# Score blocks that add key differences to the banks, and another order in the projection bank

### What does this kernel compute?

```python
def _attn(x, ctx, Wq, Wk, Wv, Wo, bo):          # layers 1 to 3, self-attention: ctx is x, normalised
    q = (x @ Wq).reshape(b, n, HEADS, DHEAD)
    k = (ctx @ Wk).reshape(b, m, HEADS, DHEAD)
    v = (ctx @ Wv).reshape(b, m, HEADS, DHEAD)
    sim = jnp.einsum('bihd,bjhd->bhij', q, k) * DHEAD ** (-0.5)
    attn = jax.nn.softmax(sim, axis=-1)
    out = jnp.einsum('bhij,bjhd->bihd', attn, v).reshape(b, n, INNER)
    return out @ Wo + bo
```

### Which lines change?

From the second score block of a couple on, the banks aren't started anew. Block s adds the product of the queries with the difference of the keys of block s and block s - 1 to what the banks hold, so that the row maxima are added in the first block only. The differences are split into a high part (KD) and a low part (written where the keys' low part stood): ScalarE copies the keys twice, VectorE subtracts the shifted copy, ScalarE rounds the difference, and GpSimd subtracts to get the low part. In the projection bank the values of the next couple now come ahead of the queries of the one after it. The third maxima (t = 3) and their row_max come ahead of the score block 2, and on GpSimd the sum of the first two exponentials comes ahead of the normalising. Outside the loop, xhat is half as large, the second half of it is written after the first layer-0 projections, and the matmuls that fill waiting time read ones in fp32r in place of zeros in bf16. The diff, cut to the loop:

```diff
...
@@ -133,8 +131,12 @@
 
         QK = sb("QK", [128, RING, 4, T], f32r)
         QHI, QLO, KHI, KLO = range(4)
+        KD = sb("KD", [128, 2, T - 128], f32r)
+        K_step = sb("K_step", [128, 2, T - 128])
+        flat_K_step = K_step.rearrange("p r k -> p (r k)")
         QM = sb("QM", [128, 2, T], f32r)
         ones_r = sb("ones_r", [128, 128], f32r)
+        ones_row = ones_r[0:1, :].bitcast(f32)
         ones_c = sb("ones_c", [128, D])
         sel = sb("sel", [128, TB])
         mcol = sb("mcol", [128, 2, D])
...
@@ -579,6 +582,12 @@
                     ins = pool.tensor_tensor(Psum[:, :, :], Psum[:, :, :], Pt[:, c % 2, s, :, :], ALU.add)
                     ins.then_inc(p_part if s == 2 else p_sum, 1)
 
+            def key_steps_lo(c):
+
+                pool.wait_ge(kd_hi, c + 1)
+                pool.tensor_tensor(QK[:, c % RING, KLO, 128:T], K_step[:, c % 2, :], KD[:, c % 2, :].bitcast(f32),
+                                   ALU.subtract).then_inc(kd_lo, 1)
+
             def normalise(c):
                 pool.wait_ge(o_copied, c + 1)
                 pool.wait_ge(l_spread, c + 1)
...
@@ -622,10 +630,12 @@
                 for i in range(PAIRS):
                     c, n = g * PAIRS + i, i * PLACES
                     fill.upto(n + 0.5)
+                    fill.upto(n + 1)
+                    key_sum(c, 1)
                     if c >= 1:
                         normalise(c - 1)
-                    fill.upto(n + 1)
-                    key_sum(c, 1)
+                    if c + 1 < COUPLES:
+                        key_steps_lo(c + 1)
                     fill.upto(n + 2)
                     if c < COUPLES - 1:
                         key_sum(c, 2)
...
@@ -881,7 +893,14 @@
 
             def k_out(c):
                 act.wait_ge(k_ready, c + 1)
+                if c >= 2:
+                    act.wait_ge(kd_lo, c - 1)
+                act.activation(K_step[:, c % 2, :], ps[:, X_BANK, 0:T - 128], ACT.Copy)
                 act.activation(QK[:, c % RING, KHI, :], ps[:, X_BANK, :], ACT.Copy).then_inc(k_hi, 1)
+
+            def key_steps_hi(c):
+                act.wait_ge(k_cut, c + 1)
+                act.activation(KD[:, c % 2, :], K_step[:, c % 2, :], ACT.Copy).then_inc(kd_hi, 1)
 
             def q_out(c):
                 act.wait_ge(q_ready, c + 1)
...
@@ -948,15 +969,17 @@
                         k_out(c + 2)
                     fill.upto(n)
                     exps(c, 1)
+                    if c + 1 < COUPLES:
+                        key_steps_hi(c + 1)
                     if c >= 1:
                         sums_out(c - 1)
                     fill.upto(n + 1)
+                    if c + 1 < COUPLES:
+                        v_out(c + 1)
+                    exps(c, 2)
                     if c + 2 < COUPLES:
                         q_out(c + 2)
-                    exps(c, 2)
                     fill.upto(n + 2)
-                    if c + 1 < COUPLES:
-                        v_out(c + 1)
                     exps(c, 3)
                     fill.upto(n + 3)
                     if b == 1 and l + 1 < LOOP_LAYERS:
...
@@ -1258,8 +1281,9 @@
 
             def k_rest(c):
                 dve.wait_ge(k_hi, c + 1)
-                dve.tensor_tensor(QK[:, c % RING, KLO, :], ps[:, X_BANK, :], QK[:, c % RING, KHI, :].bitcast(f32),
-                                  ALU.subtract).then_inc(k_lo, 1)
+                dve.tensor_tensor(QK[:, c % RING, KLO, 0:128], ps[:, X_BANK, 0:128],
+                                  QK[:, c % RING, KHI, 0:128].bitcast(f32), ALU.subtract)
+                dve.tensor_tensor(K_step[:, c % 2, :], ps[:, X_BANK, 128:T], K_step[:, c % 2, :], ALU.subtract).then_inc(k_cut, 1)
 
             def q_rest(c):
                 dve.wait_ge(q_hi, c + 1)
...
@@ -1371,13 +1395,12 @@
                     if c >= 1:
                         inverse_sums(c - 1)
                     fill.upto(n + 1)
+                    if c + 1 < COUPLES:
+                        maxima(c + 1, 3)
+                        build_maxima(c + 1)
                     if c + 2 < COUPLES:
                         q_rest(c + 2)
-                    if c + 1 < COUPLES:
-                        maxima(c + 1, 3)
                     fill.upto(n + 2)
-                    if c + 1 < COUPLES:
-                        build_maxima(c + 1)
                     fill.upto(n + 2.5)
                     if c + 2 < COUPLES:
                         maxima(c + 2, 0)
...
@@ -1870,22 +1893,26 @@
                 pe.wait_ge(ln_lo, g + 1)
                 if c == 1:
                     pe.wait_ge(q_lo, 1)
-                elif c >= 2:
-                    pe.wait_ge(v_done, c - 1)
+                elif c == 2:
+                    pe.wait_ge(v_done, 1)
+                elif c >= 3:
+                    pe.wait_ge(q_lo, c)
                 project(c, 1).then_inc(k_ready, 1)
 
             def q_proj(c):
-                pe.wait_ge(k_lo, c + 1)
-                if c >= 3:
-                    pe.wait_ge(l_turned, c - 2)
+                pe.wait_ge(k_cut, c + 1)
+                if c >= 2:
+                    pe.wait_ge(v_done, c)
                 project(c, 0).then_inc(q_ready, 1)
 
             def values(c):
                 g, i = c // PAIRS, c % PAIRS
                 l, b = layer_of(g), batch_of(g)
                 pe.wait_ge(wvo_loaded, 16 * (l + 1))
-                if c + 1 < COUPLES:
-                    pe.wait_ge(q_lo, c + 2)
+                if c == 0:
+                    pe.wait_ge(q_lo, 2)
+                elif c == 1:
+                    pe.wait_ge(k_cut, 3)
                 else:
                     pe.wait_ge(l_turned, c - 1)
                 for t in range(TB):
...
@@ -1914,20 +1941,26 @@
 
             def scores(c, s):
                 if s == 0:
-                    pe.wait_ge(k_lo, c + 1)
+                    pe.wait_ge(k_cut, c + 1)
                     pe.wait_ge(q_lo, c + 1)
                     pe.wait_ge(m_built, c + 1)
                 if c + s >= 1:
                     pe.wait_ge(s_exp, 4 * c + s)
+                if s == 1:
+                    pe.wait_ge(kd_lo, c + 1)
                 q = QK[:, c % RING, :, :]
-                keys = slice(s * 128, (s + 1) * 128)
-                for n, (k_part, q_part) in enumerate(((KHI, QHI), (KHI, QLO), (KLO, QHI))):
+                low = q[:, KLO, s * 128:(s + 1) * 128]
+                high = q[:, KHI, 0:128] if s == 0 else KD[:, c % 2, (s - 1) * 128:s * 128]
+                for n, (k_part, q_part) in enumerate(((high, QHI), (high, QLO), (low, QHI))):
                     for e in range(2):
                         own = slice(D * e, D * e + D)
-                        pe.matmul(ps[:, S0 + e, :], q[own, k_part, keys], q[own, q_part, :], start=n == 0, stop=False)
-                for e in range(2):
-                    own = slice(D * e, D * e + D)
-                    mm = pe.matmul(ps[:, S0 + e, :], ones_r[own, :], QM[own, c % 2, :], start=False, stop=True)
+                        mm = pe.matmul(ps[:, S0 + e, :], k_part[own, :], q[own, q_part, :], start=n + s == 0,
+                                       stop=n == 2 and s > 0, skip_group_check=True)
+                if s == 0:
+                    for e in range(2):
+                        own = slice(D * e, D * e + D)
+                        mm = pe.matmul(ps[:, S0 + e, :], ones_r[own, :], QM[own, c % 2, :], start=False, stop=True,
+                                       skip_group_check=True)
                 mm.then_inc(s_ready, 1)
 
             def weighted(c, s):
...
@@ -1946,9 +1979,13 @@
             def denominators(c):
                 pe.wait_ge(p_sum, c + 1)
                 if c + 3 < COUPLES:
-                    pe.wait_ge(k_lo, c + 4)
+                    pe.wait_ge(k_cut, c + 4)
+                elif c + 3 == COUPLES:
+                    pe.wait_ge(q_lo, COUPLES)
+                elif c + 2 == COUPLES:
+                    pe.wait_ge(v_done, COUPLES)
                 else:
-                    pe.wait_ge(v_done, min(c + 2, COUPLES))
+                    pe.wait_ge(l_turned, COUPLES - 1)
                 if c == COUPLES - 1:
                     pe.wait_ge(p_late, 1)
                 parts = (Psum,) if c < COUPLES - 1 else (Psum, Psum_last)
...
@@ -2064,15 +2101,15 @@
                         denominators(c - 1)
                         weighted(c - 1, 3)
                     fill.upto(n + 1)
+                    if c + 1 < COUPLES:
+                        values(c + 1)
+                        row_max(c + 1, 3)
+                    scores(c, 2)
                     if c + 2 < COUPLES:
                         q_proj(c + 2)
-                    scores(c, 2)
                     if c + 1 < COUPLES:
-                        row_max(c + 1, 3)
+                        turn_max(c + 1)
                     fill.upto(n + 2)
-                    if c + 1 < COUPLES:
-                        values(c + 1)
-                        turn_max(c + 1)
                     scores(c, 3)
```

(61 more changed lines are left out.)

### What did one profiled run look like?

One profiled execution on the slowest core, in us unless ns is written; L12 is line 12 of the kernel. 1 busy time (PEld: TensorE's weight loads), 2 busy tenths in 40 slices (PEclk: granted clock), 3 DMA queues, 4 the chain that ended last, 5 costly groups with the idle time before them and its releaser, 6 DMA issues.

```text
span 1090.0 us, 16394 instructions
## 1 busy us (share of the span) xinstructions
PE 1029.0 (94%) x6308; PEld 588.8 (54%) x6308; DVE 671.2 (62%) x1402; ACT 550.1 (50%) x782; POOL 566.3 (52%) x476
## 2 busy tenths in 40 slices
PE   8899988899999999999999999999999999999978
PEld 3554554445565555555546655454554566555535
DVE  3865651667555675666765667666676655856452
ACT  3465545345564556544565545654356554554323
POOL 5323333256564756566565647567474656563521
PEclk9999999899999999999999999999999999999999
DMA  3230101000012000011001200000000000000000
GB/s 88 69 112 25 54 1 39 2 1 1 19 50 69 1 1 2 1 39 40 1 1 37 69 1 2 1 1 2 1 1 2 29 1 1 1 1 10 1 1 10
DMA packets 14077, 21.34 MB, mean 20 GB/s; under 512 B 1840, under 2 KB 11664, under 8 KB 13328
## 3 DMA queue, kind: packets, MB, share of 16 engines
q1 hardware_dynamic: 12848, 19.77, 6.1%
q10 hardware_dynamic: 1056, 0.52, 0.2%
q0 software_dynamic: 96, 0.00, 0.0%
HBM read 17.67 MB, written 0.52 MB: 17 GB/s over the span
## 4 chain that ended last, share of the span: by engine, by line
PE 74%; DVE 11%; ACT 7%; issue 4%; POOL 4%; DMA 0%; SPq 0%; POOLq 0%; DVEq 0%; ACTq 0%
PE ps L1941 14%; PE ps L1927 12%; PE ps L1892 3%; PE ps L1601 3%; PE ps L1906 3%; PE ps L1930 3%; PE ps L1863 2%; PE ps L1958 2%; PE ps L1677 2%; ACT xhat L652 2%; PE ps L1738 2%; PE ps L1701 2%; PE ps L1658 2%; PE ps L1469 2%; PE ps L1705 2%
## 5 line engine op out<-in xcount | busy, mean ns | idle before, releaser
L1271 DVE TENSOR_REDUCE mcol<-ps 128x2 f32<-128x1024 f32 x192 | 233.9, 1218 | 148.5 <-PE ps L1906 147.5
L899 ACT ACTIVATE room<-ps 128x1024 f32<-128x1024 f32 x192 | 196.6, 1024 | 189.2 <-PE ps L1930 188.9
L579 POOL TENSOR_TENSOR Psum<-Psum,room 128x1024 f32<-128x1024 f32 x94 | 222.8, 2370 | 18.9 <-ACT room L899 9.6
L1941 PE MATMUL ps<-room,V 128*64 128x512 f32 x768 | 196.3, 611 | 0.0
L1927 PE MATMUL ps<-QK 64*128 64x512 f32 x1152 | 185.8, 427 | 2.2 <-ACT room L899 2.2
L587 POOL TENSOR_TENSOR room<-O_l,spread 128x512 f32<-128x512 f32 x47 | 60.1, 1278 | 237.6 <-issue 178.3
L1927 PEld LDWEIGHTS ps<-QK 64*128 64x128 f32 x1152 | 93.8, 185 | 80.2 <-issue 57.6
L575 POOL TENSOR_TENSOR Psum<-room 128x1024 f32<-128x1024 f32 x48 | 113.8, 2371 | 21.3 <-ACT room L899 21.3
L1941 PEld LDWEIGHTS ps<-room,V 128*64 128x64 f32 x768 | 42.3, 135 | 76.2 <-issue 75.1
L1906 PE MATMUL ps<-QK 64*128 64x512 f32 x384 | 78.1, 400 | 4.7 <-DVE QM L1275 4.1
L1288 DVE RECIPROCAL Lc<-O_l 32x8 f32<-32x8 f32 x384 | 74.8, 195 | 12.1
(11 more groups left out here) (239 smaller groups left out, 1711.5 us busy)
## 6 DMA issues: line engine op xcount, KB each, us to landing
wraw<-in_w_attn SPq DMA_DIRECT2D x3, 1024.0 KB, 6.1
wx<-in_w_cross SPq DMA_DIRECT2D x3, 1024.0 KB, 7.4
room<-in_w_attn SPq DMA_DIRECT2D x3, 1024.0 KB, 5.9
wc<-in_w_ctx SPq DMA_DIRECT2D x3, 768.0 KB, 5.3
wf<-in_w_ff SPq DMA_DIRECT2D x3, 768.0 KB, 5.8
QK<-hTl SPq DMA_DIRECT2D x32, 64.0 KB, 2.0
wqk<-in_w_qk SPq DMA_DIRECT2D x8, 129.0 KB, 2.2
wf<-in_w SPq DMA_DIRECT2D x1, 768.0 KB, 7.4
```

What stands on the lines that cost most here:

```text
L579: ins = pool.tensor_tensor(Psum[:, :, :], Psum[:, :, :], Pt[:, c % 2, s, :, :], ALU.add)
L899: act.activation(Pt[:, c % 2, s, :, :], ps[:, S0:S0 + 2, :], ACT.Exp, scale=SCALE).then_inc(s_exp, 1)
L1271: dve.tensor_reduce(mcol[:, :, t], ps[:, M0:M0 + 2, :], X, ALU.max, negate=True).then_inc(d_max, 1)
L1941: mm = pe.matmul(ps[own, O_BANK, :], V[:, c % 2, s, own], Pt[:, c % 2, s, e, :], start=s == 0, stop=s == TB - 1)
```

### What were the times without the change?

| | |
|---|---|
| median of three runs | 1094.5 us |
| the profiled execution, time / span | 1091.77 / 1090.0 us |
| mean granted TensorE clock | 0.989 |
| busy: TensorE, VectorE, GpSimd, ScalarE | 1029.0, 671.2, 566.3, 550.1 us |
| chain that ended last: TensorE, VectorE, ScalarE, GpSimd | 74%, 11%, 7%, 4% |

### What happened to the run time?

New time over old: 0.9864, so faster.

The changed kernel takes 1076.78 us (median of four runs, 1075.69 to 1079.5) against 1092.29 us before (1088.84 to 1094.68). The ratio is 0.9864, with a 95% interval of 0.9841 to 0.9887: faster by 1.4%, or 15 us. The time lies near the upper end of the forecast range of 1045 to 1080 us, and the gain is a little under half of the 32 us that were forecast. The profiled execution took 1075.69 us, its span is 1073.9 us and the granted clock 0.989.

The account below looks back on a forecast made before the run. The prediction took TensorE to set the attention loop's time. From 1094.5 us it took 34 us for matmuls leaving and 8 us for the values' shorter wait, and added 10 us for waits: 1062 us, range 1045 to 1080.

Parts of the forecast that it names:

- What bounds the kernel: In the attention loop TensorE, busy 117.94 of 120 us, sets the time, so what leaves its stream should leave the time.
- all waits that come back: Between third and fourth score blocks, a projection and short transpose face the exponential's 1.02 us: 0.2 us a couple, 10 us.
- The size of the matmuls: Row-maximum matmuls behind the later score blocks leave TensorE's stream: 144 pairs at 0.235 us, 34 us saved.
- The order: Values wait for the older keys' remainder, not the queries' low part (13.0 us in all): 8 us won.
- The added work: Per couple two ScalarE copies, a GpSimd subtraction, a split VectorE subtraction; fits, engines being busy 62, 68, 78 of 120 us.
- the longer way of the keys out of the bank: Added steps lengthen the keys' way out of the projection bank by about 0.6 us, before the values and the denominators.
- The strongest way to the other side: Where tail work runs out, two waits cost 0.9 us a couple, 43 us: 1096 us; chances 0.05 within half a per cent, 0.04 slower.
- the exponential laid bare: Where interleaved tail work runs out, the bare exponential shows each couple; with the longer bank chain 0.9 us, 43 us.

### Why was the prediction right on the direction and wrong on the size?

The kernel became faster, as forecast, but by 15 us and not by 32 us. The main cause: of the 34 us of matmuls that left TensorE's stream, about 15 came back as waits for results that had been hidden behind them, and another 12.7 were taken by the added copies and subtractions on the other engines. Runs of the four combinations, as ratios to the kernel before, show it:

| all with the new order | no added work | added work |
|---|---|---|
| row maxima behind every block | 0.9923 | 1.0021 |
| row maxima behind the first block only | 0.9748 | 0.9864 (the change) |

Down a column stands what the shorter stream is worth, 1.75% or 1.57%, 19 or 17 us. Along a row stands what the added work costs, 0.98% or 1.16%, 10.7 or 12.7 us. The new order by itself is worth 0.77%, 8.4 us. Together: 8.4 + 19 - 12.7 = 14.9 us. Each of these differences is known to about 4 us.

**What bounds the kernel.** The prediction took a TensorE that is busy for 98% of a stretch for one that sets the time, so that what leaves its stream leaves the time, and it put all waits that come back at 10 us. That is the step that failed: about 28 us came back, 15 us without any added work and 12.7 us through it. TensorE was the longest, but the results that it takes from the other engines came only just in time. With 34 us less to issue and nothing added anywhere, VectorE's share of the chain that ended last went from 6% to 22%, TensorE's idle time before the transposes of the row maxima, which wait for VectorE's third maxima, from 2.1 to 4.9 us, and the time fell by 19 us only. Some of what came back can't be seen as idle time, since a matmul's record runs on while the next one is held up. Counted from one matmul's start to the next one's, those transposes took 6.6 us more, about half of the 12.5 us that came back between the two profiled executions. In the change TensorE's idle time grew by 9.6 us, while its busy time fell by 25.7 us and not by the 33.5 us that the maxima matmuls lost from start to start: the rest is overlap of the records that was lost. The Trainium skill has a rule on the busy share: "Trainium Kernel Development and Optimization", under Best Practices, says to judge the distance to the roofline not by the busy share of matmuls, but by MFU, the useful work, and by the busy share of weight loads. The traces agree with the first half: the matmuls' share is 94% before, 93% in the change and 94% in the kernel with the maxima once and nothing added, which is 2.5% faster. The weight loads' share doesn't tell the three apart either: it is 54% in each.

**The size of the matmuls.** A pair of the matmuls that add the row maxima was counted at 0.235 us, the step of the chain of waits, and not at the 398 ns of its busy time. The changed kernel's chain has the pair at 0.24 us again. "TensorE: Matmul & The Clock Gate", a page of the Trainium skill, explains under "Step-by-step: what each phase is for" that the drain of one matmul overlaps the fill of the next; the trace agrees, with records of 0.39 to 0.40 us whose successors start 0.23 to 0.24 us later. The issue time was read rightly; what it is worth was not.

**The order.** For the values, which no longer wait for the queries' low part, 8 us were counted. With the new order alone the kernel took 1084.8 us, 0.77% or 8.4 us less than before, and this wait fell from 13.0 to 0.8 us in its trace. The size was right, in part by luck: the order also moves the third maxima and GpSimd's sum, and it raised the wait of the later score blocks for the exponential from 2.2 to 4.9 us. How much the values alone are worth no run shows.

**The added work.** The prediction said that it fits because ScalarE, GpSimd and VectorE are busy for 62, 68 and 78 of 120 us. It put the longer way of the keys out of the bank at 0.6 us, and that was right: copies and subtractions take 1.92 us (487, 593, 291 and 548 ns) where they took 1.29 us (597 and 690 ns). What it costs was not: the added work alone cost 10.7 us with the long stream and 12.7 us with the short one, more than the 10 us that were charged for all waits. An average busy share doesn't tell whether an engine is free when it is needed. GpSimd runs without a pause for 11 us late in a half, and its 1.0 us of subtraction ended its sum later by just that, so that the denominators waited 2.7 us once TensorE came earlier. With the added work the denominators' matmuls take 4.8 us more from start to start, and the values' matmuls 5.0 us more; their idle time for VectorE, which turns the denominators out of the projection bank, is 4.6 us, and 1.7 us without the added work. With GpSimd's subtraction alone cut to 32 of 384 columns the kernel took 1072.4 us, 5.9 us less than the change. With all added steps cut to 32 columns it took 1063.0 us, 7.2 us less again and as much as without them (1063.7 us): it is their length that costs. Whether the steps and signals themselves cost nothing isn't shown, because that run shortens VectorE's old key subtraction as well, and so the keys' way out of the bank is as long as without the added work (1.26 and 1.28 us).

**The strongest way to the other side** named two waits, a longer way of the keys out of the bank and the exponential laid bare, at 0.9 us a couple, 43 us. The kind was right, and so was the judgement that not every couple would show it in full: 28 us in 48 couples are nearly 0.6 us a couple. What was laid bare wasn't mainly the exponential: the wait of the later score blocks for it was 2.2 us before, 4.9 us with the new order alone and 5.1 us in the change, and the waits for GpSimd's sum (0.9 to 8.2 us) and VectorE's third maxima (2.1 to 4.9 us) grew as much or more.

What stays open: the 15 us of bare waits were not split further by a run. The traces put about half of them at the transposes of the row maxima; how much each of VectorE's steps ahead of them (the sums' inverse, the maxima) would give if it were shorter wasn't tried. ScalarE's and VectorE's added columns were shortened only together.

### What carries over to other kernels?

When an engine is busy for 98% of a loop in which every other one hands it something each round, count its saved issue time as an upper bound and look in the trace for how late the other results come today: here 34 us were worth 19. Work that moves to less busy engines isn't free because their mean share is low; find the stretch where their queue has no pause, and ask whether the added step stands ahead of something that the first engine waits for. A run that takes the work away and adds none, beside one that adds the work and takes none away, splits a half-won gain in two runs.

### What did the runs show of the hardware?

The added operations give durations at two sizes in this kernel, 384 and 32 columns on 128 partitions: 1009 and 254 ns for GpSimd's subtraction, 487 and 194 ns for ScalarE's copy out of PSUM, 548 and 180 ns for VectorE's subtraction from PSUM. By the differences over 352 columns a column costs 2.1 ns on GpSimd, 0.83 ns on ScalarE and 1.05 ns on VectorE. So the difference of 384 keys costs the three engines together more time (1.0 us on ScalarE in two copies, 1.0 us on GpSimd, 0.16 us more on VectorE) than the three pairs of matmuls that it spares TensorE, 0.7 us a couple.
